# One attention and expert layer on one core: each tile's context, experts and base product at other places in the step order, and the second norm's rows turned by VectorE and a DRAM scratch

### Which function is being tuned?

```python
def reference(x, wq, bq, wk, bk, wv, bv, wl, bl, gate_w, base_w, base_b, lora_A, lora_B):
    # x: (2, 2048, 1024) float32; 32 heads of 32; the scores are taken across the heads of one row
    h = layernorm(x)
    q = (h @ wq.T + bq).reshape(B, S, 32, 32)
    k = (h @ wk.T + bk).reshape(B, S, 32, 32)
    v = (h @ wv.T + bv).reshape(B, S, 32, 32)
    probs = softmax(einsum('bshd,bstd->bsht', q, k) / sqrt(32))
    x = x + einsum('bsht,bstd->bshd', probs, v).reshape(B, S, 1024)
    h = layernorm(x)
    top2, selected = top_k(einsum('bsd,ed->bse', h, gate_w), 2)        # 8 experts
    w_full = sum(one_hot(selected, 8) * softmax(top2)[..., None], axis=2)
    low = einsum('bsd,erd->ebsr', h, lora_A)                           # rank 16
    return x + h @ base_w.T + base_b + 2.0 * einsum('ebsr,eor,bse->bso', low, lora_B, w_full)
```

### Which lines change?

- In step t TensorE now makes: scores of t, k of t+1, q of t+1, context of t, v of t+1, experts of t-1, base of t-1. So the experts and the base of a tile come one tile later against its context than before. Tile 1's k, q and v move into the first step.
- The rows after the second norm are no longer turned by TensorE (eight transposes into attn_ps), save for the last tile. VectorE turns them in blocks of 32 x 32 (turn_x2); four transfers write the blocks into their places in a DRAM scratch, and one transfer, issued by ScalarE's queue, brings them back (park_x2, fetch_x2).
- Their low halves are made by GpSimd instead of VectorE, and ScalarE makes all four block-diagonal copies of v (VectorE made one).
- The attention result is kept in a buffer of its own until the base product is added; k and q are turned in another buffer than v and the probabilities.
- In the last step the base product of tile 30 runs between the scores and the context of tile 31, and the tail has one stretch of filler matmuls fewer.

The core of the diff (for the ScalarE and VectorE steps only the lines after the change are shown):

```diff
+        turn_dram = nc.dram_tensor("turn_dram", (P, HID), F32, kind="Internal").ap()
+        parked = turn_dram.rearrange("(b c) (k q t) -> q c k b t", b=NQ, k=KC, q=NQ)
...
+        def park_x2(queue, p, quads):
+            queue.wait_ge(x2_turned, p + 1)
+            for q in quads:
+                src = x2_flat[q * QD:(q + 1) * QD, :].rearrange("c (k b t) -> c k b t", k=KC, b=NQ)
+                queue.dma_start(parked[q], src).then_inc(x2_parked, 16)
...
+                if t >= 2:
+                    store(t - 2)
+                if t > 1 and t + 3 < T:
+                    load_rows(t + 3)
+                if t + 1 < T:
+                    first_hi(t + 1)
+                    first_lo(t + 1)
+                if t == 1:
+                    load_rows(4)
+                if t + 1 < T:
+                    load_res(t + 1)
+                if t + 3 < T:
+                    load_quads(t + 3)
+                if t + 1 < T:
+                    park_x2(sp, t, (0, 1))
                 if t == 1:
                     sp.wait_ge(w_lo_done["base"], KC)
                     load_bias("base")
...
+            def x2_low(p):
+                pool.wait_ge(x2hi_ready, p + 1)
+                nc.gpsimd.tensor_tensor(x2_lo, x2_f32, x2_hi, ALU.subtract).then_inc(x2lo_ready, 1)
...
             def x2_high(p):
-                act.wait_ge(turned2, p + 1)
-                nc.scalar.copy(x2_hi, rows_ps).then_inc(x2hi_ready, 1)
+                if isinstance(p, int) and p == T - 1:
+                    act.wait_ge(turned2, 1)
+                    nc.scalar.copy(x2_hi, rows_ps).then_inc(x2hi_ready, 1)
+                else:
+                    act.wait_ge(x2_fetched, 16 * (p + 1))
+                    if isinstance(p, int) and p == 0:
+                        act.wait_ge(w_lo_done["base"], 2)
+                    else:
+                        act.wait_ge(base_acc, 2 * p)
+                    nc.scalar.copy(x2_hi, x2_f32).then_inc(x2hi_ready, 1)
+            def fetch_x2(p):
+                act.wait_ge(x2_parked, 16 * NQ * (p + 1))
+                act.dma_start(x2_flat, turn_dram).then_inc(x2_fetched, 16)
...
+            def step(t):
                 one = isinstance(t, int) and t == 1
                 x2_high(t - 1)
+                spread(t, (0,))
+                exponentials(t)
+                if not tile(t, 1):
+                    gate_exp(t - 1)
                 if one:
                     high_parts("base", w_hi["base"], 5, 6)
+                spread(t, (1, 2))
+                probabilities_high(t)
+                if one:
+                    normalise_quads(3)
+                spread(t, (3,))
                 if one:
                     high_parts("base", w_hi["base"], 6, 7)
+                if not tile(t, 1):
+                    low_copy(t - 1)
+                    return
+                k_high(t + 1)
                 if one:
                     high_parts("base", w_hi["base"], 7, KC)
+                if tile(t, 3):
+                    row_statistics(t + 3)
+                if tile(t, 2):
+                    x1_high(t + 2)
+                q_high(t + 1)
+                park_x2(act, t, (2, 3))
+                gate_exp(t - 1)
+                if tile(t, 3):
+                    normalise_quads(t + 3)
+                fetch_x2(t)
+                low_copy(t - 1)
+                v_high(t + 1)
...
+            def turn_x2(p):
+                dve.wait_ge(xn2_ready, p + 1)
+                if tile(p, 2):
+                    dve.wait_ge(xlo_ready, p + 3)
+                else:
+                    dve.wait_ge(x2lo_ready, p)
+                nc.vector.transpose(x2_flat, x2_rows_in).then_inc(x2_turned, 1)
...
+            def step(t):
+                one = isinstance(t, int) and t == 1
+                if not one:
+                    finish(t - 2, 0)
+                    finish(t - 2, 1)
+                shift(t)
+                if one:
+                    base_split(4, 5)
+                elif tile(t, 2):
+                    turn_quads(t + 2)
+                if not tile(t, 1):
+                    return last_step(t)
+                sum_exponentials(t)
+                probabilities(t)
+                dve.wait_ge(vt_ready, t + 1)
+                add_bias(t + 1, 0, FIRST, 0, a_acc, a_biased)
+                add_bias(t + 1, 1, FIRST, 1, a_acc, a_biased)
                 if one:
                     base_split(5, 6)
+                probabilities_low(t)
+                turn_first(t + 1)
                 if one:
                     base_split(6, 7)
+                dve.wait_ge(at_ready, t + 2)
+                add_bias(t + 1, 0, SECOND, 2, b_acc, b_biased)
+                if one:
+                    turn_quads(3)
+                add_bias(t + 1, 1, SECOND, 0, b_acc, b_biased)
                 if one:
                     base_split(7, KC)
+                turn_context(t)
+                first_low(t + 1)
+                attention_end(t)
+                turn_second(t + 1)
+                stats2(t)
+                norm2(t)
+                if tile(t, 2):
+                    x1_low(t + 2)
+                turn_x2(t)
+                gate_top(t - 1)
+                dve.wait_ge(bt_ready, t + 2)
+                add_bias(t + 1, 0, "v", 1, v_acc, v_biased)
+                add_bias(t + 1, 1, "v", 2, v_acc, v_biased)
+                gate_rest(t - 1)
+                turn_third(t + 1)
+                low_low(t - 1)
...
+            def scores(t):
                 pe.wait_ge(ctx_turned, t)
+                if tile(t, 2):
+                    pe.wait_ge(quad_copied, 2 if isinstance(t, int) and t == 1 else t + 2)
                 pe.wait_ge(adiag_ready, 2 * 16 * NQ * (t + 1))
                 pe.wait_ge(b_lo_ready, t + 1)
                 attend(scored)
+            def step(t):
+                one = isinstance(t, int) and t == 1
+                scores(t)
+                if not tile(t, 1):
+                    experts(t - 1)
+                    dense_all(t - 1)
+                    context(t)
+                    dense_lora(t - 1)
+                    return
+                keys(t + 1)
+                queries(t + 1)
+                if one:
+                    pe.wait_ge(quad_copied, 3)
+                context(t)
+                values(t + 1)
+                experts(t - 1)
+                if tile(t, 3):
+                    pe.wait_ge(ctx_turned, t + 1)
+                    spread_stats(t + 3)
                 if one:
                     dense_first()
-                elif nxt:
+                else:
                     dense_all(t - 1)
-                else:
-                    dense_halves(t - 1)
+                dense_lora(t - 1)
...
             def tail(t):
                 pe.wait_ge(b_biased, 2 * t)
-                keep_busy(KC)
-                context(t - 1)
-                turn_low(t - 2)
-                dense_lora(t - 2)
                 keep_busy(2 * KC)
...
```

More of the change, by code:

```diff
@@ L235, in block_kernel @@
         low_ps = ps("low_ps", [P, HALF])
-        w_loaded = {g: [sem(f"w_{g}_loaded{k}") for k in range(KC)] for g in GROUPS}
+        w_loaded = {g: [sem(f"w_{g}_loaded{k}") for k in range(KC)] for g in ("k", "q", "base")}
+        w_loaded["v"] = w_loaded["k"]
+        loads = {"k": 1, "q": 1, "v": 2, "base": 1}
         ag_loaded = sem("ag_loaded")
@@ L378, in block_kernel, with pipeline @@
         v_low_ps = dense_acc[0][:, 0:P]
-        quad_ps = low_ps[:, 3 * P:3 * P + 2 * NQ]
         def rows(ap, t):
             return ap[bass.ds(t * P, P), :]
[L384 to L390, removed]
+        def park_x2(queue, p, quads):
[3 more added lines that the diff above has]
+                queue.dma_start(parked[q], src).then_inc(x2_parked, 16)
+        def pipeline(eng, first_step, step, tail):
+            first_step()
+            step(1)
+            with eng.Fori(2, T - 3) as t:
+                step(t)
+            for last in range(T - 3, T):
+                step(last)
             tail(T)
@@ L456, in first_lo, with load_rows, load_res, store @@
                 spread_k(1, t)
[L458 to L464, removed]
-                else:
[L466 to L476, removed]
+            def load_rows(t):
+                sp.wait_ge(x1_turned_ready, t - 1)
+                sp.dma_start(ld, rows(x, t)).then_inc(ld_loaded, 16)
+            def load_res(t):
+                sp.wait_ge(x1_ready, t)
+                sp.dma_start(res, rows(x, t)).then_inc(res_loaded, 16)
+            def store(p):
+                sp.wait_ge(base_free, 2 * p + 4)
+                sp.dma_start(rows(out, p), xfin).then_inc(y_stored, 16)
+            load_quads(1)
+            first_hi(0)
+            first_lo(0)
+            sp.wait_ge(w_lo_done["v"], KC)
+            sp.dma_start(res, rows(x, 0)).then_inc(res_loaded, 16)
+            load_rows(2)
+            load_quads(2)
+            first_hi(1)
+            first_lo(1)
+            load_rows(3)
+            load_res(1)
+            park_x2(sp, 0, (0, 1))
```

(94 more changed lines are left out.)

369 lines of the change are left out of this document (170 added, 199 removed).

### What does the profiler show before the change?

The page is one execution under the profiler, slowest core; times in us unless marked ns, Lnnn a source line. Parts: engine busy times, 40 slices in busy tenths (PEclk is TensorE's granted clock), DMA queues, the critical chain, the costliest instruction groups (busy, mean ns, idle before and its releaser), DMA issues.

```text
span 1307.2 us, 30518 instructions
## 1 busy us (share of the span) xinstructions
PE 1274.2 (97%) x12580; PEld 677.3 (52%) x12580; DVE 1115.5 (85%) x1614; ACT 673.4 (52%) x1030; POOL 302.8 (23%) x305
## 2 busy tenths in 40 slices
PE   6897999999999999999999999999999999999997
PEld 4564445555554555555455555545555554555553
DVE  5799888889888888888888888888888888888885
ACT  4865355554445556444554644455454445545430
POOL 0111222222222222222222222222222222222220
PEclk9998999999999999999999999999999999999999
DMA  9722322212322221233222123322212332221210
GB/s 374 271 62 69 82 65 64 64 63 65 80 80 64 64 67 61 64 80 80 64 66 66 60 64 80 80 64 68 74 51 64 80 80 65 69 74 48 48 50 33
DMA packets 162011, 103.72 MB, mean 79 GB/s; under 512 B 135616, under 2 KB 136640, under 8 KB 161984
## 3 DMA queue, kind: packets, MB, share of 16 engines
q1 hardware_dynamic: 161984, 103.36, 28.2%
HBM read 69.78 MB, written 16.78 MB: 66 GB/s over the span
## 4 chain that ended last, share of the span: by engine, by line
PE 89%; DVE 7%; DMA 2%; issue 1%; ACT 0%; DVEq 0%; SPq 0%; POOL 0%
PE acc L1350 24%; PE acc L1359 24%; PE dense_acc L1499 23%; PE attn_ps L1452 7%; PE attn_ps L1460 2%; PE dense_acc L1509 2%; DMA work<-wT_dram 2%; PE low_ps L1484 1%; PE low_ps L1483 1%; PE low_ps L1482 1%; PE dense_acc L1514 1%; PE dense_acc L1529 1%; PE dense_acc L1381 1%; DVE base_parts L885 1%; DVE v_parts L885 0%
## 5 line engine op out<-in xcount | busy, mean ns | idle before, releaser
L1499 PE MATMUL dense_acc<-base_parts,x 128*128 128x512 f16 x1488 | 331.2, 380 | 0.0
L366 ACT COPY work<-work 32x512 f16<-32x512 f16 x380 | 233.5, 614 | 8.5
L1499 PEld LDWEIGHTS dense_acc<-base_parts,x 128*128 128x128 f16 x1488 | 143.4, 98 | 168.2 <-issue 2.0
L1021 DVE SCALAR_TENSOR_TENSOR work<-acc,acc_to_a,biases_sb 128x512 f32<-128x512 f32 x192 | 143.6, 749 | 37.1 <-PE acc L1359 34.6
L540 POOL TENSOR_TENSOR work<-work 128x1024 f16<-128x1024 f32 x32 | 68.2, 2131 | 241.3 <-ACT work L773 237.3
L1350 PE MATMUL acc<-w_hi_k,x_hi 128*128 128x512 f16 x496 | 118.4, 382 | 0.0
L1359 PE MATMUL acc<-w_hi_k,x_lo 128*128 128x512 f16 x496 | 118.0, 381 | 0.0
L1359 PE MATMUL acc<-v_parts,x_lo 128*128 128x512 f16 x496 | 117.2, 379 | 0.0
L1350 PE MATMUL acc<-v_parts,x_hi 128*128 128x512 f16 x496 | 117.2, 379 | 0.0
L1359 PE MATMUL acc<-w_hi_q,x_lo 128*128 128x512 f16 x496 | 117.2, 379 | 0.0
L1350 PE MATMUL acc<-w_hi_q,x_hi 128*128 128x512 f16 x496 | 117.1, 379 | 0.0
(11 more groups left out here) (216 smaller groups left out, 2161.2 us busy)
## 6 DMA issues: line engine op xcount, KB each, us to landing
work<-x_dram SPq DMA_DIRECT2D x64, 512.0 KB, 3.5
work<-work SPq DMA_DIRECT2D x256, 64.0 KB, 2.0
work<-x_dram SPq DMA_DIRECT2D x124, 128.0 KB, 3.2
out_dram<-work SPq DMA_DIRECT2D x31, 512.0 KB, 2.7
work<-wT_dram SPq DMA_DIRECT2D x16, 512.0 KB, 9.9
v_parts<-wT_dram SPq DMA_DIRECT2D x8, 512.0 KB, 13.3
base_parts<-wT_dram SPq DMA_DIRECT2D x5, 512.0 KB, 11.3
biases_sb<-bias_dram SPq DMA_DIRECT2D x4, 512.0 KB, 11.5
```

The lines of the kernel that those rows point to most:

```text
L366: copy(diag[c * QD:(c + 1) * QD, :, c, j::NQ, :], src).then_inc(vdiag_ready, 1)
L1021: nc.vector.scalar_tensor_tensor(out=ev[:, s], in0=acc[bank][:, :], scalar=acc_to_a[:, i:i + 1], in1=bias[g][:, s], op0=ALU.mult, op1=ALU. ...
L1499: nc.tensor.matmul(dense_acc[n][:, :], rows_part[:, k, :], w_part[:, k, cols], start=(k == 0 and m == 0), stop=False)
```

### How fast was the old version?

| | before |
|---|---|
| time, median of 3 runs (lowest to highest) | 1309.74 us (1308.74 to 1310.04) |
| the profiled execution's own time | 1309.05 us |
| span of the profiled execution | 1307.2 us |
| PE (TensorE matmul) busy | 1274.2 us, 97% |
| DVE (VectorE) busy | 1115.5 us, 85% |
| ACT (ScalarE) busy | 673.4 us, 52% |
| POOL (GpSimd) busy | 302.8 us, 23% |
| DMA packets; share of 16 engines on the main queue | 162011; 28.2% |
| chain of waits that ended last, by engine | PE 89%, DVE 7%, DMA 2%, issue 1% |

### Did it help?

The edit hardly moved the run time (-0.24%).

| | before | after |
|---|---|---|
| time, median (lowest to highest) | 1309.89 us (1305.94 to 1312.37), 12 runs | 1306.78 us (1305.19 to 1309.05), 12 runs |
| ratio to before, 95% interval | | 0.9976 (0.9967 to 0.9985) |
| the profiled execution's own time; its span | 1309.05; 1307.2 us | 1306.03; 1304.2 us |
| TensorE busy; rest of the span | 1274.2; 33.0 us | 1249.7; 54.5 us |
| VectorE, ScalarE, GpSimd busy | 1115.5, 673.4, 302.8 us | 1064.7, 752.3, 419.0 us |

The kernel is 0.24% faster, about 3 us, where 31 us were forecast. TensorE lost 24.5 us of work, where 27.0 us were to go, and gained 21.5 us of idle time.

A forecast was written before the change was run, and what follows sets the result against it. TensorE was taken to bound the kernel, busy for all of 300 to 600 us. The sum: 1309.7 - 27.0 (turns) - 4 (opening) = 1278.7 us; predicted 1279 us, range 1270 to 1293 us.

The forecast's parts named there:

- 31 turns of 0.87 us go: TensorE, steady state: the second norm's eight transposes a tile (0.87 us) leave for 31 of 32 tiles, 27.0 us in all.
- VectorE keeps up in a steady step, and the scratch hides behind a base product: Steady step: VectorE stays at about 87%; the scratch transfers take some 8 us there and back, with a base product to hide it.
- The opening gives 4 us back: At the start, k, q and v of one more tile before the first base product recover about 4 of TensorE's 9.1 us idle.
- Nothing net from the tail: At the kernel's end: the new order was expected to bring no net change in time.
- The way to the other side: ScalarE's list or VectorE's late low half delays the context 1 us or more every step; about 1313 us; slower: 0.05.

### Why was the prediction wrong?

**The main cause.** Call a step the stretch from TensorE's scores of one tile to those of the next. The change makes each steady step 0.83 us shorter, 22.4 us over 27 steps, and makes the two first steps of the new order 22.5 us longer (19.0 and 3.5 us). In those two steps TensorE stands idle for 22.2 us, before for 2.2 us: it waits for the lists of the other engines, several of which have something late standing ahead of something urgent. That it is not TensorE's own work that holds it there is shown by 48 extra matmuls (10.4 us) between v and the scores of tile 1, which cost nothing that can be measured (1306.42 against 1306.78 us). That places in the lists hold it is shown by moving five of them, with the new order of TensorE's steps kept, and the turn still going through the scratch: four gave something, one nothing, and together they took the kernel to 1294.22 us (ratio to before 0.9883 against 0.9976), and the scores of tile 3 from 218.9 to 206.7 us. In the kernel before they are at 199.3 us. So about 12 us of the loss are explained by runs; steps 1 and 2 together are still 9.8 us longer than before (92.6 against 82.8 us).

**"31 turns of 0.87 us go": right.** In the steady state a step fell from 38.04 to 37.21 us. Putting eight transposes a step back as filler brought 38.04 us again and cost 21.3 us. TensorE's busy time fell by 24.5 us in all: 27.0 us of turns and about 1.7 us of filler matmuls of the tail went (8 at 0.216 us), and some 4 us came back in the first two steps, 3.5 us of them in the first, where the mean granted clock fell from 0.90 to 0.80.

**"VectorE keeps up in a steady step, and the scratch hides behind a base product": right.** Between 300 and 600 us TensorE is busy for the whole 300 us, VectorE for 253.1 us, 84% (the prediction had about 87%; its own terms give 86%). The scratch's way there and back takes 10.3 us in a steady step (8 us were expected) and hides under the base product. The Trainium skill, page "DMA: Bandwidth & Descriptors", section "Anatomy of one DMA — SWDGE (gpsimd) path", says that the DMA engines do not wait on semaphores, but that the sequencer that issues a transfer waits first. The trace agrees: ScalarE did nothing for 6.3 us in front of a parking transfer whose input wasn't there. The same section says that most of the fixed 2 us of a transfer issued by GpSimd is the receipt of the last write. The transfers here were issued by SyncE and ScalarE, and no run splits their time: the parking transfers landed 4.0 to 4.4 us (medians) after their issue, the fetch 3.2 us.

**"The opening gives 4 us back": this step failed, and it is nearly the whole error.** Up to the scores of tile 3 the prediction had the kernel 6.6 us ahead (three turns of 0.87 us and the 4 us); it was 19.6 us behind. These 26.2 us are nearly all of the 28.1 us between 1278.7 and 1306.78 us; steady steps that gave 0.83 and not 0.87 us are 1.1 us more. The prediction took TensorE's 9.1 us of idle time in the opening for a hole behind VectorE's weight splits and reasoned that more TensorE work ahead of the first base product would fill it. But TensorE waited there for results of other engines, in the kernel before:

```profile
102.99 1.09 PE L1460 MATMUL attn_ps<-ident,work 128*128 128x128 f32 x8 [3.07 <-DVE work L982]
...
116.53 2.75 PE L1452 MATMUL attn_ps<-work 128*32 128x128 f16 x96 [3.61 <-POOL work L540]
...
134.23 0.60 PE L1514 MATMUL dense_acc<-lora_up,low 128*128 128x512 f16 x2 [2.18 <-DVE low L941]
```

These are VectorE's normalisation of tile 0, GpSimd's low half of q of tile 1, and VectorE's low part of the experts' product. The second wait stands in the same place after the change, and is 5.65 us long. Work put into a hole only helps if the hole is waiting for nothing else. The prediction did not go through the other engines' lists of the first two steps, where there is no steady state yet: no base product runs between v and the scores of tile 1, so v of tile 1 is still being biased, turned and split when its scores are done, the weights of the base are still being split, and the new transfers wait for results that come in the same step. TensorE's idle time between 100 and 300 us rose from 9.1 to 27.9 us. That the kernel still came out 3 us faster was not reasoned: 22.4 us of gain and 22.5 us of loss happened to be of one size, and what is left is near what two more turns and the filler, ahead of and behind these steps, gave (0.9 + 0.9 + 1.7 us).

What the loss was made of, by runs: loading tile 4's rows behind k's low halves of tile 2 cost 5.3 us; the scratch waits ahead of tile 1's exponentials on ScalarE 1.8 us, though the wait on TensorE that went with them was 6.9 us long; parking tile 0's rows ahead of ready work 1.0 us; GpSimd's bias addition behind v's low half 1.9 us by the medians (3.1 us by the ratios); the base bias loaded behind the parking transfers nothing that could be measured.

**What stays open.** In the kernel with all five places moved the scores of tile 3 are still 7.4 us later than before. With the four places other than GpSimd's moved, ScalarE is busy almost without a gap from 123 to 143 us, with all sixteen pieces of v's block-diagonal copy (10.1 us, of which VectorE made four pieces before) between three weight parts and the turned rows' high half, and the context waits 4.2 us for it. Behind that wait TensorE's own list sets the time, in part at the lower clock (mean 0.85 in the first step of this kernel, 0.90 before). That these copies are the rest is read from the trace and was not tried. Which share of the loss is the scratch's and which is the new order's own was not separated either: turning on TensorE in the new order would need a free place for the result, and no such kernel was run.

**"Nothing net from the tail": right.** From the scores of tile 30 to the end it is 80.9 us before and 80.7 us after: a turn and the filler matmuls (0.9 and 1.7 us) went, and the experts' product of one tile more (1.6 us) came in.

**The way to the other side** that the prediction named, a context late by 1 us in every step, did not come about in steady steps. Its mechanism, ScalarE with four copies of v and the scratch waits in one list, is seen in the first step: the wait for the exponentials there, and, once that was mended, one of 5.3 us of the context for the copies of v.

### What carries over to other kernels?

A reordered pipeline has to be costed twice: the steady step by what leaves the bounding engine's list, and each of the first steps by itself, through every engine's list, for what is ready when. An idle stretch of the bounding engine at the start is not room that new work fills; a stretch of filler put there tells in one run whether that engine sets the pace from there to its next wait. And a wait's length is not its price: here a 6.9 us wait, taken away, gave 1.8 us, and a 9.6 us one, shortened by 6.3 us, gave 5.3 us.

### What did the runs show of the hardware?

- VectorE's normalisation (128x1024, f32, one operand) takes 0.81 us, but 2.53 us in three places (at 111.6, 164.2 and 1248.8 us), where GpSimd's subtraction of 2.12 us had started 0.14 us before it. In the kernel before the longest is 0.817 us. In a steady step it is the other way round: GpSimd's subtraction takes 3.22 us (median) instead of 2.13 us (at 617.1 us, beside 1.2 us operations of VectorE). VectorE's subtraction for the low half of the rows took 3.37 us beside a bias addition of GpSimd and 1.21 us without it, in two kernels that differ in the place of that addition. Each is seen longer where the other runs; what they contend for was not tried.

```profile
L1081 DVE TENSOR_SCALAR work<-work,mv,columns x33: 811/812/2531, 6.7 to 1283.5; 128x1024 f32<-128x1024 f32 x33
```

```profile
L598 POOL TENSOR_TENSOR work<-work x32: 2117/3219/3239, 59.4 to 1248.7; 128x1024 f16<-128x1024 f32 x32
```

(Minimum, median and maximum in ns, of the kernel after.)

- Idle time costs a second time through the clock. Between 100 and 180 us the mean granted clock was 0.83 after, 0.94 before, and 0.89 with the 48 filler matmuls in it; after a wait of 5.65 us the 96 small matmuls of the scores took 2.75 us at a granted clock of 0.50, and without that wait 1.52 us at 1.00: these are the two levels, 1.2 and 2.4 GHz.
- The scratch nearly doubled the DMA packets (162011 to 295444) and raised the load from 0.25 to 0.41 of the engines' time in the steady state, and no steady step got longer by it: TensorE had no idle time between 300 and 600 us.
